# Flamingo block with mixture of experts on one core: new order of the last image and the first expert tiles on all queues, last rows sent in pairs between tiles, bias table split by gate and value

**Profile.** One profiled execution on the slowest core, in us unless ns is written; L12 is line 12 of the kernel. 1 busy time (PEld: TensorE's weight loads), 2 busy tenths in 40 slices (PEclk: granted clock), 3 DMA queues, 4 the chain that ended last, 5 costly groups with the idle time before them and its releaser, 6 DMA issues. The chain is left out here.

```text
span 468.1 us, 8875 instructions
## 1 busy us (share of the span) xinstructions
PE 406.7 (87%) x2446; PEld 260.9 (56%) x2447; DVE 267.9 (57%) x770; ACT 183.0 (39%) x377; POOL 201.8 (43%) x434
## 2 busy tenths in 40 slices
PE   2986999888999989989859695779999999991997
PEld 1666888764655656656537252334444444440997
DVE  3567488742665764872864561747755566552464
ACT  3554555556276445454532241122222222321232
POOL 3227354431112226405434727545545544453662
PEclk9996999998799988977896779789999999996799
DMA  8469700240000001101152212533333333315892
GB/s 227 158 200 410 288 2 0 104 160 2 2 1 1 1 1 51 49 1 48 50 203 85 100 41 84 177 117 111 117 117 103 103 120 108 115 67 194 279 363 107
DMA packets 26765, 52.30 MB, mean 112 GB/s; under 512 B 6293, under 2 KB 17610, under 8 KB 26474
## 3 DMA queue, kind: packets, MB, share of 16 engines
q1 hardware_dynamic: 21306, 36.13, 23.0%
q0 software_dynamic: 4992, 15.66, 8.9%
q10 hardware_dynamic: 432, 0.07, 0.1%
HBM read 32.99 MB, written 18.87 MB: 111 GB/s over the span
## 5 line engine op out<-in xcount | busy, mean ns | idle before, releaser
L1063 PE MATMUL bank<-w,aT 128*128 x312 | 146.8, 614 | 0.8 <-ACT aT L748 0.7
L1063 PEld LDWEIGHTS bank<-w,aT 128*128 128x128 f32 x312 | 58.7, 199 | 60.7 <-issue 60.7
L434 POOL TENSOR_SCALAR shift<-mv 128x2 f32<-128x2 f32 x24 | 7.5, 313 | 99.8 <-DVE mv L1164 99.6
L1455 DVE TENSOR_TENSOR kbd<-bank,b 128x512 f32<-128x512 f32 x39 | 26.9, 691 | 35.4 <-PE bank L1063 35.3
L748 ACT ACTIVATE aT<-bank 128x256 f32<-128x256 f32 x39 | 14.9, 383 | 79.8 <-PE bank L1054 79.8
L667 ACT ACTIVATE b<-bank 77x512 f32<-77x512 f32 x64 | 32.7, 590 | 30.0 <-PE bank L928 30.0
L1232 DVE TENSOR_REDUCE mx<-bank 128x4 bf16<-128x308 f32 x64 | 25.7, 465 | 19.6 <-PE bank L903 19.5
L546 POOL DMA_INDIRECT hidden_dram<-xk,numbers_u x26 | 28.4, 1093 | 11.7 <-issue 11.7
L545 POOL TENSOR_TENSOR carrier<-zeros 128x1 f32<-128x1 f32 x39 | 7.8, 200 | 56.5 <-DVE xk L1460 30.3
L804 PE MATMUL bank<-ident,z 128*128 128x128 f32 x96 | 18.3, 323 | 13.3 <-ACT z L600 11.6
L600 ACT ACTIVATE z<-xres,shift,rstd 128x256 f32<-128x256 f32 x48 | 26.2, 597 | 4.8 <-POOL shift L437 4.8
(11 more groups left out here) (181 smaller groups left out, 884.6 us busy)
## 6 DMA issues: line engine op xcount, KB each, us to landing
w<-in_w SPq DMA_DIRECT2D x8, 1024.0 KB, 14.4
b<-hidden_dram SPq DMA_DIRECT2D x16, 512.0 KB, 4.8
b<-in_b SPq DMA_DIRECT2D x2, 2048.0 KB, 7.6
z<-slots_dram SPq DMA_DIRECT2D x26, 136.0 KB, 2.1
xres<-in_x SPq DMA_DIRECT2D x8, 256.0 KB, 4.8
out_dram<-xr SPq DMA_DIRECT2D x8, 256.0 KB, 3.4
kbd<-slots_dram SPq DMA_DIRECT2D x13, 136.0 KB
slots_dram<-zeros SPq DMA_DIRECT2D x8, 136.0 KB, 1.8
```

Source lines behind the costliest of these rows:

```text
L1063: ins = pe.matmul(hid[w][m][:, :], slT[w][:, kt, :], w_1[:, bass.ds(e, 1), kt, m * F:(m + 1) * F].rearrange("p e f -> p (e f)"), start=(kt ...
L1455: dve.tensor_tensor(val_h[w], hid[w][0][:, :], bias[0], ALU.add).then_inc(val_ready, 1)
```

**Old kernel.**

- median of 3 runs: 473.48 us (468.31 to 477.98)
- the profiled execution's time: 469.93 us
- its span, mean granted clock of TensorE: 468.1 us, 0.909
- busy: TensorE, VectorE, ScalarE, GpSimd: 406.7, 267.9, 183.0, 201.8 us
- first tile's first matmul, last tile's last matmul: 253.4, 421.6 us

**Computes.**

```
logits = z @ Wg.T; the 2 best experts of each token, softmax weights normalised
for e in 8 experts:
    h = z @ W1[e].T + b1[e]; a, b = split(h)     # 2 x 512
    out += ((a * sigmoid(b)) @ Wo.T + bo) * weight_of(token, e)
x = x + tanh(g_ffn[1]) * out
```

**Change tried.**

- GpSimd: note(0, 0..2) goes from the end of step m = 6 to behind all steps; output_shift(7) takes its place; scatter(2, 0) and scatter(2, 1) follow the notes, with inverse_deviation3(7) between them. The rows of pair 3 leave turn 0: one group of two DMAs after each of the three parts of turn 2, the fourth after the first part of turn 3.
- TensorE: ranks of pair 2 ahead of weigh(7, 0); transpose3(7), logits(7) and ranks of pair 3 inside (0, 2), (1, 0) and (1, 2), the take-ins shifted with them. The transposes of image 7 go to another bank.
- VectorE: choose(2) ahead of the first early table, weights(2) ahead of attended(7), tiles (1, 0) and (1, 1) ahead of place(3), the last table between (2, 1) and (2, 2), output biases one for each turn.
- ScalarE: the same order as TensorE's; router(3) after the gate of (1, 1).
- SyncE: the padding behind the loads of turn 3 in place of turn 2; the bias table is laid out gates first, then values, and the values come in two halves, each as soon as one half of the probabilities of image 7 is used.

```
@@ -124,7 +124,7 @@
         w_1 = sb("w_1", [P, E, KT, 2 * F])
-        b_1 = sb("b_1", [P, E, 2 * F])
+        b_1 = sb("b_1", [P, 2, E, F])
         chan = sb("chan", [P, 4, KT])
@@ -310,6 +310,9 @@
             return (gen[0], dens)[n % 2]
+
+        def row_bank(n):
+            return gen[1] if n < B - 1 else gen[0]
@@ -350,7 +353,7 @@
             sp.wait_ge(o_ps, B)
-            sp.dma_start(b_1[:, 0:E // 2, :], d["b_1"][:, 0:E // 2, :]).then_inc(s_b1, 16)
+            sp.dma_start(b_1[:, 0, :, :], d["b_1"][:, 0, :, :]).then_inc(s_b1, 16)
@@ -363,17 +366,19 @@
             load_slots(0)
-            sp.wait_ge(pv_done, KT * B)
-            sp.dma_start(b_1[:, E // 2:E, :], d["b_1"][:, E // 2:E, :]).then_inc(s_b1, 16)
+            for k in range(KT):
+                half = slice(k * E // KT, (k + 1) * E // KT)
+                sp.wait_ge(pv_done, KT * (B - 1) + k + 1)
+                sp.dma_start(b_1[:, 1, half, :], d["b_1"][:, 1, half, :]).then_inc(s_b1v, 16)
             for i in range(1, EARLY[1]):
...
             sent_by(sp, sent, IT - 1)
-            load_slots(EARLY[1])
+            for i in range(EARLY[1], EARLY[2] - 1):
+                load_slots(i)
             pad(sp, range(0, E))
-            for i in range(EARLY[1] + 1, EARLY[2]):
-                load_slots(i)
+            load_slots(EARLY[2] - 1)
             sp.wait_ge(tab_ready, 1)
@@ -482,27 +487,30 @@
-            def scatter(p, k, images=range(2)):
...
+            def put(p, k, u):
                 after(pool, slot_ready, p + 1)
                 after(pool, weights_ready, p + 1)
+                if k == 1:
+                    after(pool, sent_first[u], 16 * TT * (p + 1))
+                after(pool, z3_ready, 2 * p + u + 1)
+                pool.tensor_tensor(z3[(2 * p + u) % 4][:, :, D:D + 2], meta[:, p, k, TT * u:TT * (u + 1), :],
+                                   zeros[:, 0:2 * TT].rearrange("p (t c) -> p t c", t=TT), ALU.add)\
+                    .then_inc(meta_put[u], 1)
+
+            def send_rows(p, k, u):
+                pool.wait_ge(meta_put[u], TOPK * p + k + 1)
+                pool.tensor_tensor(carrier[:, 3 + u:4 + u], zeros[:, 0:1], zeros[:, 0:1], ALU.add)
+                for t in range(TT):
+                    c = k * 2 * TT + TT * u + t
+                    pool.indirect_dma_start(
+                        out=slots_dram, out_offset=bass.IndirectOffsetOnAxis(ap=slot[p % 2][:, c:c + 1], axis=0),
+                        in_=z3[(2 * p + u) % 4][:, t, :], in_offset=None).then_inc((sent_first, sent)[k][u], 16)
+
+            def scatter(p, k):
+                for u in range(2):
+                    put(p, k, u)
+                for u in range(2):
+                    send_rows(p, k, u)
@@ -526,18 +534,17 @@
                     inverse_deviation(2 * B + m + 2)
-                if image(m):
+                if m < B - 1 and image(m):
                     output_shift(m)
-                if image(m - 1):
+                if image(m - 1) and image(m):
                     inverse_deviation3(m - 1)
-                for p in range(IT - 1):
+                for p in range(IT - 2):
                     if m == 2 * p + 3:
                         scatter(p, 0)
-                    if m == min(2 * p + 4, B - 1):
+                    if m == 2 * p + 4:
                         scatter(p, 1)
                 if m == B - 2:
-                    for w in range(WAYS):
-                        note(0, w)
+                    output_shift(B - 1)
@@ -551,26 +558,39 @@
-            def turn(i, between=lambda: None):
+            def turn(i, rows_between=()):
+                groups = list(rows_between) + [None] * WAYS
+
+                def between(w):
+                    if groups[w] is not None:
+                        put(IT - 1, *groups[w])
+                        send_rows(IT - 1, *groups[w])
+
                 free(i, 0)
...
                 send(i, 2)
-                between()
+                between(0)
                 free(i, 1)
...
                 send(i + 1, 0)
+                between(1)
                 free(i, 2)
...
                 send(i + 1, 1)
-
-            def last_rows():
-                for k in range(TOPK):
-                    scatter(IT - 1, k)
-
+                between(2)
+
+            for w in range(WAYS):
+                note(0, w)
+            scatter(IT - 2, 0)
+            inverse_deviation3(B - 1)
+            scatter(IT - 2, 1)
             send(0, 0)
             send(0, 1)
-            turn(0, last_rows)
-            with pool.Fori(1, TURNS - 1) as i:
+            turn(0)
+            turn(1)
+            turn(2, ((0, 0), (0, 1), (1, 0)))
+            turn(3, ((1, 1),))
+            with pool.Fori(4, TURNS - 1) as i:
                 turn(i)
@@ -692,7 +712,7 @@
                 after(act, r_ps, B)
-                act.activation(zc[n % 2][:, :, :], halves(gen[1]), ACT.Copy).then_inc(aT3_ready, 1)
+                act.activation(zc[n % 2][:, :, :], halves(row_bank(n)), ACT.Copy).then_inc(aT3_ready, 1)
@@ -763,18 +783,24 @@
             take_in(0, 0)
+            table(ACT.Sigmoid)
             take_in(0, 1)
-            table(ACT.Sigmoid)
             gate(0, 0)
...
             take_in(1, 0)
+            gate(0, 2)
+            take_in(1, 1)
+            gate(1, 0)
+            take_in(1, 2)
+            gate(1, 1)
             router(IT - 1)
             table(ACT.Sigmoid, 1)
-            gate(0, 2)
-            with act.Fori(1, TURNS - 1) as i:
+            take_in(2, 0)
+            gate(1, 2)
+            with act.Fori(2, TURNS - 1) as i:
                 slot_turn(i, True)
@@ -967,7 +993,7 @@
                 after(pe, aT3_ready, n)
-                transposes(halves(gen[1]), z3[n % 4]).then_inc(z3T_ps, 1)
+                transposes(halves(row_bank(n)), z3[n % 4]).then_inc(z3T_ps, 1)
@@ -1019,13 +1045,15 @@
                     less_maxima(m, 1)
+                if m == B - 1:
+                    ranks_of(IT - 2)
                 if image(m):
...
                     weigh(m, 1)
-                for p in range(IT - 1):
+                for p in range(IT - 2):
                     if m == 2 * p + 3:
@@ -1071,37 +1099,47 @@
+            def third_of_first():
+                pe.wait_ge(x3_done, B)
+                take_in(0, 2)
+
+            def rows_between():
+                transpose3(B - 1)
+                take_in(1, 0)
+
             def logits_between():
                 logits(B - 1)
-                take_in(1, 0)
+                take_in(1, 1)
+
+            def third_of_second():
+                pe.wait_ge(lg_taken, B)
+                take_in(1, 2)
...
                 ranks_of(IT - 1)
-                take_in(1, 1)
-
-            def last_take_in():
+                take_in(2, 0)
+
+            def third_of_third():
                 pe.wait_ge(rank_taken, IT)
-                take_in(1, 2)
+                take_in(2, 2)
...
             project(B - 1)
-            pe.wait_ge(slT_ready, this(0, 0))
-            take_in(0, 1)
             pe.wait_ge(exp_done, 8 * B)
-            hidden(0, 0, lambda: None)
-            pe.wait_ge(x3_done, B)
-            hidden(0, 1, lambda: take_in(0, 2))
-            pe.wait_ge(slT_ready, this(0, 1))
-            transpose3(B - 1)
+            hidden(0, 0, lambda: take_in(0, 1))
+            hidden(0, 1, third_of_first)
             pe.wait_ge(num_ready, B)
             pe.wait_ge(lg_taken, B - 1)
-            hidden(0, 2, logits_between)
-            hidden(1, 0, ranks_between)
-            hidden(1, 1, last_take_in)
-            hidden(1, 2, lambda: take_in(2, 0))
+            hidden(0, 2, rows_between)
+            hidden(1, 0, logits_between)
+            hidden(1, 1, third_of_second)
+            hidden(1, 2, ranks_between)
             pe.wait_ge(early_ready, 2)
-            for i in range(EARLY[1], EARLY[2]):
+            hidden(2, 0, lambda: take_in(2, 1))
+            hidden(2, 1, third_of_third)
+            hidden(2, 2, lambda: take_in(3, 0))
+            for i in range(3, EARLY[2]):
                 slot_turn(i, True)
@@ -1431,27 +1469,31 @@
                     maxima(m + 1, 1)
+                if m == B - 1:
+                    weights(IT - 2)
                 if image(m):
                     attended(m)
-                for p in range(IT - 1):
+                for p in range(IT - 2):
                     if m == 2 * p + 3:
...
                     take_logits(m - 1)
-                for p in range(IT - 2):
-                    if m == 2 * p + 4:
-                        output_bias(p)
+                if m == 4:
+                    output_bias(0)
                 if m == B - 2:
+                    choose(IT - 2)
                     early_table(tab, fills[(IT - 2) % 2], 0)
...
-            def slot_tile(i, w):
+            def slot_tile(i, w, first=False):
                 e = dve.value_load(tile_w[0:1, bass.ds(WAYS * i + w, 1)], min_val=0, max_val=E - 1)
```

(58 more changed lines are left out.)

**Effect.** The kernel now needs 3.6% less time.

The kernel after takes 453.25 us, median of 4 runs (452.72 to 460.28); the one before, beside it, 470.89 us (467.98 to 477.98). The executions of the kernel after are of two kinds, a shorter and a longer one: three of these four took 452.7 to 453.8 us, the fourth and all four of a later repeat 460.3 to 462.1. The ratio is 0.9641, 95% interval 0.9538 to 0.9745. The profiled execution has a span of 451.6 us (468.1 before) and a mean granted clock of 0.946 (0.909).

A forecast was written before the change was run, and what follows sets the result against it. TensorE was bound by its own work from 314 us; before that, queue order made it wait 19.2 us in four gaps. 332.18 - 1.9 - 314.7 = 15.6 us gained gave 454.3 or 457.9; forecast 456, range 446 to 467.

The forecast's parts named there:

- The first gap and the start: TensorE before tile (0, 0): the 4.58 us gap goes and the tile starts 6.8 us earlier, bounds 4.5 and 8.
- The rows of image 7 and pair 2: Turns 0 to 2: waits of 1.0 and 0.5 us; TensorE reaches the take-in of (3, 0) 26.4 us ahead.
- The prediction's own sign of being right: No TensorE gap over 1 us from pair 2's ranks to turn 2; one of 5 to 10 us late in turn 4.
- What is late next: Before (5, 0): GpSimd's 20.1 us chain to pair 3's last row lands the load at 314.7, a gap of about 8 us.
- The padding and the bias: SyncE's padding behind turn 3's loads is hidden with no room; the bias table's value half in two pieces costs nothing.
- Sum: Take-in of (5, 0): 332.18 - 1.9 - 314.7 = 15.6 us gained, 454.3 us for the profiled execution.
- The rule weighed: Shared ports of VectorE and GpSimd lock exclusively, making sends between tiles dearer; the forecast took the trace's 0.96 to 0.98 us.
- rival (a): Row issues beside tiles each wait for a VectorE operation: queue 6 us longer, gain 9.6, about 462 us; chance 0.15.
- Rival (b): GpSimd keeps pace, the last table hidden in VectorE's slack: gain 19 to 22 us, about 449; chance 0.15.
- the two anchors: Two bases for the forecast time, profiled execution 469.93 us and median 473.48, giving 454.3 and 457.9 after the gain.
- (c): The first gap before the transposes stays: 6.8 us fall away, gain 8.8, about 463 us; chance 0.08.
- (d): GpSimd's backlog does not drain and TensorE waits every turn: slower, near 480 at 3 us; chance 0.05 with other losses.

The follow-up runs named there:

- e1: Kernel after with only the three notes of turn 0 put back to the end of step 6 on GpSimd; 463.94 us.
- e2: Kernel after with all four groups of rows of pair 3 sent in one piece after the first part of turn 2; 451.97 us.
- e3: Kernel after with the four groups of rows of pair 3 one turn earlier, three in turn 1 and one in turn 2; 449.07 us.
- e4: Kernel after with VectorE's last table behind turn 3 instead of between (2, 1) and (2, 2); 447.81 us.
- e5: Kernel after with SyncE's eight padding writes back behind turn 2's loads; 457.71 us.
- e9: Kernel after with the value half of the bias table in one load of 2 MB instead of two of 1 MB; 452.73 us, one execution.
- e8: Kernel after with GpSimd's tile send ahead of free and note in turns 2 and 3; 460.6 us, one execution.
- e6: Kernel after with rows of pair 3 one turn earlier and the padding split, four writes after load (3, 0), four after load (3, 1); 441.47 us.
- after_again: Kernel after, unedited, run again on another chip; 460.91 us.
- e7: e6 with the last table in two parts and the output bias of pair 1 moved into turn 3; 445.23 us.

**Why the prediction was right.**

*The first gap and the start.* Forecast 6.8 us earlier (4.5 to 8); against the last scores of image 7 the first expert matmul came 18.2 us later before (235.05 to 253.20) and 10.0 now (234.28 to 244.32): 8.1 us, just past the upper bound. The sum had put the first tile 6.4 us behind the transposes (240.2 to 246.6), for a wait until the reciprocal and the weights of pair 2 were done; it was 4.84 us, at a granted 1.00, and the reciprocal made TensorE wait only 0.43 us. e1 shows the cause of the gap itself.

*The rows of image 7 and pair 2.* Forecast waits of 1.0 us before (1, 0) and 0.5 before (2, 0): 1.35 and 0.55. (The prediction's own sign of being right, no gap over 1 us up to turn 2, fails by this 0.35 us.) The take-in of (3, 0) was forecast 26.4 us ahead; by the same anchor it is 28.2 (308.39 and 279.37). Not forecast: 0.80 us before (3, 1), behind the same table that I had in the sum for GpSimd's sake; I had not followed ScalarE's take-in behind the gate of (2, 2).

*What is late next.* Forecast: the last rows of pair 3, a gap of about 8 us and 2.5 us of late loads before it; measured 9.12 and 0.43. The chain was mis-sized in two terms that partly cancel, which is luck. It is 21.5 us and not 20.1, as three of its four tile sends take 1.56 us and the first 1.31, not 1.12 each (the prediction's own terms make 6.3 us for four sends, 19.9 in all and an end at 309.1, where it wrote 6.5, 20.1 and 309.5). And it starts some 2 us earlier with everything ahead of it. The take-in of (5, 0) came 18.4 us ahead by the anchor, forecast 17.5. The longer sends stood in the profile before, just ahead of the one that the sum took its price from:

```profile
293.03 1.55 POOL L546 DMA_INDIRECT hidden_dram<-xk,numbers_u  x1 [0.17 <-issue]
...
295.53 1.56 POOL L546 DMA_INDIRECT hidden_dram<-xk,numbers_u  x1 [0.17 <-issue]
```

e2 and e3 show what holds the take-in: move the sends of rows and the gap moves or goes. The same chain begins behind VectorE's table (e4).

*The padding and the bias.* Costed at nothing, and right: (4, 0) had no gap over 0.4 us in one profile, 0.98 in the repeat, so it really had no room. Put back, the padding costs 4.0 us (e5); early rows bring it onto the path (e3). The bias in one load: nothing (e9).

*Sum.* Forecast 15.6 us from one profile to the other, 454.3 us for the profiled execution; the stretch gained 16.1, the spans 16.5, and the profiled execution took 453.75 us. Half clock after the gap cost 2.3 us and not 1.9.

*The rule weighed.* The Trainium skill's exclusive lock on a shared pair of ports ("SBUF — State Buffer", "SBUF: two separate sides") agrees with e8: what GpSimd starts beside g ends 0.50 us (a send) to 0.56 us (the small addition) later. In the kernel after this costs 0.44 us over the forecast for each of three sends, not the 6 us of rival (a): the row issues stay at 0.96 to 1.01 us, as they do not start beside g, and one that starts beside an addition that reads PSUM (300.13, beside the addition from 299.85) is not longer. g is not alone in it: the first send (1.31 us from 287.06) runs beside the output bias, which like g reads two tensors from SBUF, and in e4 a send beside the table takes 1.23 us (304.59). Which operands do it was not tested. Rival (b) is refuted for this kernel, but e4 shows what it described: with the table out of the way the chain ended 4 us earlier. (Its gain of 19 to 22 us is 450 to 453 us by the mean of the two anchors, not 449.) (c) and (d) did not come.

**What to carry to other kernels.**

When a gap is taken away, follow the queue of the engine that caused it to the next deadline, entry by entry: each send of rows costs its issue wherever it stands, and what counts is which load comes behind it. An instruction that waits in an in-order queue costs whoever's work lies behind it; here three small notes in the wrong place were half of the gain. When work can go to several places (padding, rows, tables), put it where the queue waits anyway, and look for the load behind it at each place: here the rows gained by going a turn earlier (e3), the padding lost 4.0 us by going earlier (e5), and split into two waits of SyncE it cost nothing that shows (e6).

**What the runs showed of the hardware.**

TensorE's clock in a stretch that no edit touches came out differently from execution to execution of one kernel. The same kernel twice, 110 to 130 us (after, then after_again; columns as in the earlier trace rows):

```profile
110.00:130.00 20.00, 18.55 (x244) 11.24 (x247) 10.06 (x31) 12.72 (x29) 3.39 (x7) 1.00 0.01 2
```

```profile
110.00:130.00 20.00, 18.77 (x178) 9.94 (x177) 7.29 (x19) 8.47 (x18) 3.89 (x7) 0.74 0.01 2
```

A granted clock of 1.00 in the one, of 0.74 in the other, and the last ranks of pair 2 begin at 235.72 and 244.26 us. Two executions of one kernel thus differ by more than most edits here do. The nine edited kernels go the same way: in the five profiles with 1.00 in this window (e1, e2, e3, e7, e9) those ranks begin at 234.6 to 239.5 us, in the four with 0.74 (e4, e5, e6, e8) at 240.8 to 243.7. The window is not all of it, as the spread within each group shows. What decides it was not found.
